# Block diagonals of two small layers prepared during layer L0 and kept in DRAM, and softmax weights computed ahead of the add for x3

### What does this kernel compute?

```python
x = x + _L0_cond_ref(x, W_gate, W_up, W_down, A_gate, B_gate, A_up, B_up, A_down, B_down, itok_B_2_6, 0)
x = x + _L1_cond_ref(x, itok_B_0_15, L1_cond_weights)
x = x + _L2_cond_ref(x, itok_B_0_7, L2_cond_W, L2_cond_Wr, L2_cond_A, L2_cond_B)
x = x + _L3_cond_ref(x, L3_cond_weights, itok_B_0_15)

# L0: silu(gate) * up, then down (512 -> 1376 -> 512), each with a rank 16 adapter picked by batch
# L1 and L3: a 32x32 channel mix picked by batch
W = weights[condition]
return jnp.einsum('bct,bcd->bdt', x, W)
# L2
base = jnp.einsum('btd,od->bto', x, W)
logits = jnp.einsum('btd,ed->bte', x, Wr) + bias[:, None, :]      # bias: 5 at the batch's own id
topw, topi = jax.lax.top_k(logits, 2)
weights = jax.nn.softmax(topw, axis=-1)
gates = jnp.sum(jax.nn.one_hot(topi, E, dtype=weights.dtype) * weights[..., None], axis=-2)
h = jnp.einsum('btd,erd->bter', x, A)
return base + 2.0 * jnp.einsum('bter,bte,eor->bto', h, gates, B)
```

### What does the change do?

The block diagonals of all 16 tiles are made in steps 9 to 25 of L0: GpSimd multiplies, ScalarE casts the high part, GpSimd subtracts for the low part, and a DMA stores both parts (256 KB a tile) in DRAM. The first eight are loaded in the last two steps of L0, the others in the tail when L3 has freed their buffer, of which there are now eight instead of six. ScalarE and GpSimd no longer make them in the tail. In ScalarE's order the high part of x1 of tile 0 now stands ahead of the casts of L2's weights. VectorE's `route_gates` is split: its first three instructions (the softmax weights from the exponential) become `route_weights`, which for tiles 1 to 14 stands ahead of `add_x3`, while the gates and `hg` stay behind it.

```diff
+        bd_scratch = nc.dram_tensor("bd13", [NT, P, 4 * P], F32, kind="Internal").ap()
-BD = 6
+BD = 8
...
+            def store_bd(t):
+                sp.wait_ge(s_bdlo, t + 1)
+                sp.dma_start(bd_scratch[t, :, :], bd_hl13[:].bitcast(F32).rearrange("p a m n -> p (a m n)")).then_inc(s_bdout, 16)
+
+            def load_bd(t):
+                sp.wait_ge(s_bdout, 16 * (t + 1))
+                if t >= BD:
+                    sp.wait_ge(s_l3, t - BD + 1)
+                sp.dma_start(bd13_hl[:, t % BD, :, :, :].bitcast(F32).rearrange("p a m n -> p (a m n)"),
+                             bd_scratch[t, :, :]).then_inc(s_bdin[t % BD], 16)
...
+                if 0 <= s - W13_FIRST - 2 < NT:
+                    store_bd(s - W13_FIRST - 2)
...
+                    for t in range(3):
+                        load_bd(t)
                 if s == STEPS - 1:
                     sp.wait_ge(s_gu, chunk_done(1))
                     sp.dma_start(w2_parts(HC)[0], b2).then_inc(s_w[HC], 16)
+                    for t in range(3, BD):
+                        load_bd(t)
...
             for t in range(4, NT + 5):
                 if t < NT:
                     load_tile(t)
+                if BD <= t < NT:
+                    load_bd(t)
...
             for s in range(-1, STEPS):
                 for job in gathers(s):
                     gather_item(job)
-                if s == STEPS - 2:
-                    block_diagonals(0)
-                    block_diagonals(1)
+                t = s - W13_FIRST - 2
+                if 0 <= t < NT:
+                    low_bd(t)
+                if 0 <= t + 1 < NT:
+                    block_diagonals(t + 1)
                 if s == STEPS - 1:
-                    lows(0)
-                    lows(1)
-            block_diagonals(2)
-            lows(2)
+                    low_x1(0)
+                    low_x1(1)
+            low_x1(2)
             for t in range(3, NT + 4):
-                if t < NT:
-                    block_diagonals(t)
                 if 4 <= t < NT + 3:
                     low_x3(t - 4)
                 if t < NT:
-                    lows(t)
+                    low_x1(t)
...
+                if 0 <= s - W13_FIRST - 1 < NT:
+                    high_bd(s - W13_FIRST - 1)
                 if s == STEPS - 2:
+                    high_x1(0)
                     for n in range(HC):
                         high_w2(n)
-                    highs(0)
...
                 if i + 3 < NT:
-                    highs(i + 3)
+                    high_x1(i + 3)
...
-            def route_gates(t):
-
-                _, _, _, e, e1, w0, w1, ids, g0, g1 = routing_parts(t)
+            def route_weights(t):
+
+                _, _, _, e, e1, w0, w1, _, _, _ = routing_parts(t)
                 ve.wait_ge(s_exp, t + 1)
                 link(ve.tensor_scalar(e1, e, 1.0, 1.0 / SCALING, ALU.add, ALU.mult))
                 link(ve.reciprocal(w0, e1))
                 link(ve.tensor_tensor(w1, w0, e, ALU.mult))
+
+            def route_gates(t):
+
+                _, _, _, _, _, w0, w1, ids, g0, g1 = routing_parts(t)
                 ve.tensor_scalar(g0, const("iota"), ids[:, 0:1], w0, ALU.is_equal, ALU.mult)
...
                 if 1 <= i and i + 1 < NT:
                     low_x2t(i + 1)
+                if 1 <= i < NT - 1:
+                    route_weights(i)
                 if 1 <= i <= NT:
                     add_x3(i - 1)
...
             def l1(t):
                 pe.wait_ge(s_x1lo, t + 1)
+                pe.wait_ge(s_bdin[t % BD], 16 * (t // BD + 1))
```

More of the change, by code:

```diff
@@ L282, in bass_conditioned_residual_chain @@
         idx_ch = sb("idx_ch", [NT], U32)
-        w13_raw = sb("w13_raw", [NT, 2 * CH])
         x_scratch = nc.dram_tensor("x_after_l0", [ROWS, H], F32, kind="Internal").ap()
+        bd_scratch = nc.dram_tensor("bd13", [NT, P, 4 * P], F32, kind="Internal").ap()
         def const(name):
@@ L320, in bass_conditioned_residual_chain @@
         x_res = sb("x_res", [2, H], F32, mem_a)
+        w13_raw = sb("w13_raw", [2, 2 * CH], F32, mem_a)
+        bd_raw = sb("bd_raw", [2, P], F32, mem_a)
+        bd_hl13 = sb("bd_hl13", [2, 2, P], F32R, mem_a)
         mem_a.close()
@@ L336, in bass_conditioned_residual_chain @@
         x2 = sb("x2", [3, H])
-        bd_raw = sb("bd_raw", [2, 2, P])
         lang5 = sb("lang5", [NT, EXPERTS])
         order = sb("order", [2, EXPERTS], U32)
+        bd13_hl = sb("bd13_hl", [BD, 2, 2, P], F32R)
         x1_hl = sb("x1_hl", [2, 2, H], F32R)
-        bd13_hl = sb("bd13_hl", [BD, 2, 2, P], F32R)
         b2_hl, b2_raw = sb_raw("b2_hl", [2, H])
@@ L411, in bass_conditioned_residual_chain @@
         s_w = [sem(f"s_w{c}") for c in range(HC + 1)]
-        s_w13 = sem("s_w13")
+        s_w13 = [sem(f"s_w13_{i}") for i in range(2)]
+        s_bdout = sem("s_bdout")
+        s_bdin = [sem(f"s_bdin{i}") for i in range(BD)]
         s_x1in = [sem(f"s_x1in{i}") for i in range(2)]
@@ L673, in gather_item, with low_bd, low_x1 @@
                         pool.wait_ge(s_idx, N_IDX)
-                    gather(w13_raw[:, t, :], w13, idx_ch[:, t:t + 1], s_w13)
+                    if t >= 2:
+                        pool.wait_ge(s_bd, t - 1)
+                    gather(w13_raw[:, t % 2, :], w13, idx_ch[:, t:t + 1], s_w13[t % 2])
             def block_diagonals(t):
[L678 to L682, removed]
+                pool.wait_ge(s_w13[t % 2], 16 * (t // 2 + 1))
+                if t >= 1:
+                    pool.wait_ge(s_bdlo, t)
                 for m in range(2):
                     ins = pool.tensor_tensor(
-                        bd_raw[:, t % 2, m, :].rearrange("p (b d) -> p b d", b=TB),
-                        w13_raw[:, t, m * CH:(m + 1) * CH].unsqueeze(1).to_broadcast([P, TB, CH]),
+                        bd_raw[:, m, :].rearrange("p (b d) -> p b d", b=TB),
+                        w13_raw[:, t % 2, m * CH:(m + 1) * CH].unsqueeze(1).to_broadcast([P, TB, CH]),
                         const("is_ch").unsqueeze(2).to_broadcast([P, TB, CH]), ALU.mult)
                 ins.then_inc(s_bd, 1)
-            def lows(t):
+            def low_bd(t):
                 pool.wait_ge(s_bdhi, t + 1)
-                pool.tensor_tensor(bd13_hl[:, t % BD, 1, :, :], bd_raw[:, t % 2, :, :],
-                                   bd13_hl[:, t % BD, 0, :, :].bitcast(F32), ALU.subtract).then_inc(s_bdlo, 1)
+                pool.tensor_tensor(bd_hl13[:, 1, :, :], bd_raw[:], bd_hl13[:, 0, :, :].bitcast(F32),
+                                   ALU.subtract).then_inc(s_bdlo, 1)
+            def low_x1(t):
                 pool.wait_ge(s_x1hi, t + 1)
@@ L812, in exponential, with high_bd, high_x1 @@
                 sc.activation(route[:, t % 2, 17:18], route[:, t % 2, 16:17], ACT.Exp, scale=-1.0).then_inc(s_exp, 1)
-            def highs(t):
+            def high_bd(t):
+                sc.wait_ge(s_bd, t + 1)
+                if t >= 1:
+                    sc.wait_ge(s_bdout, 16 * t)
+                sc.copy(bd_hl13[:, 0, :, :], bd_raw[:]).then_inc(s_bdhi, 1)
+            def high_x1(t):
                 if t == 0:
                     sc.wait_ge(s_gu, chunk_done(1))
[L817 to L820, removed]
                 sc.wait_ge(s_x1in[t % 2], 16 * (t // 2 + 1))
@@ L833, in _ @@
                     if job == ("gate", STEPS - 1):
-                        highs(1)
+                        high_x1(1)
                     if job == ("td", NT - 1):
-                        highs(2)
+                        high_x1(2)
                         high_w2(HC)
@@ L1083, in _ @@
                     low_x2t(0)
+            route_weights(0)
             route_gates(0)
```

### What does the profiler show before the change?

The page is one execution under the profiler, slowest core; times in us unless marked ns, Lnnn a source line. Parts: engine busy times, 40 slices in busy tenths (PEclk is TensorE's granted clock), DMA queues, the critical chain, the costliest instruction groups (busy, mean ns, idle before and its releaser), DMA issues.

```text
span 593.0 us, 8737 instructions
## 1 busy us (share of the span) xinstructions
PE 570.9 (96%) x3371; PEld 511.9 (86%) x3371; DVE 319.9 (54%) x697; ACT 204.6 (35%) x413; POOL 217.6 (37%) x227
## 2 busy tenths in 40 slices
PE   5979999999999999999999999999999998999996
PEld 5768998988989898989898989898989887989895
DVE  4886353434344444443434444344444668889987
ACT  4764242323323233232332323333232533334331
POOL 5431143435252525131323223232322434556631
PEclk9999999999999999999999999999999999999999
DMA  8982334333332424242424233333334310232211
GB/s 272 369 292 82 107 114 119 111 107 122 95 132 85 139 77 138 75 135 74 135 75 134 78 132 94 116 110 115 99 107 154 119 54 19 84 96 72 72 71 72
DMA packets 30281, 68.99 MB, mean 116 GB/s; under 512 B 4704, under 2 KB 9120, under 8 KB 30240
## 3 DMA queue, kind: packets, MB, share of 16 engines
q0 software_dynamic: 10752, 37.23, 19.9%
q1 hardware_dynamic: 19344, 31.17, 16.0%
q10 hardware_dynamic: 144, 0.03, 0.0%
HBM read 60.03 MB, written 8.39 MB: 115 GB/s over the span
## 4 chain that ended last, share of the span: by engine, by line
PE 80%; DVE 12%; issue 3%; ACT 2%; POOL 1%; DMA 1%; POOLq 0%; SPq 0%; another core or an unknown queue 0%; DVEq 0%; ACTq 0%
PE gu_ps L1113 12%; PE gu_ps L1115 12%; PE gu_ps L1114 12%; PE down_ps L1113 7%; PE down_ps L1114 7%; PE down_ps L1115 7%; PE gu_ps L1120 3%; PE gu_ps L1121 3%; PE act_t L1183 3%; PE l_ps L1113 3%; PE l_ps L1115 3%; PE l_ps L1114 2%; DVE route L1012 2%; DVE w_sb L901 2%; DVE x L1030 2%
## 5 line engine op out<-in xcount | busy, mean ns | idle before, releaser
L642 POOL DMA_INDIRECT b_sel_raw<-b_gu,idx_rank x48 | 47.4, 987 | 225.0 <-PE gu_ps L1121 213.3
L1113 PE MATMUL down_ps<-wd_sb,act_hl 128*128 128x288 f32 (+1 forms) x352 | 105.0, 298 | 0.0
L1113 PE MATMUL gu_ps<-w_sb,xt 128*128 128x512 f32 x256 | 104.7, 409 | 0.0
L1114 PE MATMUL down_ps<-wd_sb,act_hl 128*128 128x288 f32 (+1 forms) x352 | 103.7, 295 | 0.0
L1115 PE MATMUL down_ps<-wd_sb,act_hl 128*128 128x288 f32 (+1 forms) x352 | 103.6, 294 | 0.0
L1115 PE MATMUL gu_ps<-w_sb,xt 128*128 128x512 f32 x256 | 100.6, 393 | 0.0
L1114 PE MATMUL gu_ps<-w_sb,xt 128*128 128x512 f32 x256 | 100.2, 392 | 0.0
L642 POOL DMA_INDIRECT a_raw<-a_all,idx_batch x64 | 74.8, 1168 | 58.1 <-DVE wd_sb L901 38.3
L759 ACT CAST act_hl<-act_t 128x256 fp32r<-128x256 f32 (+1 forms) x64 | 27.3, 453 | 141.6 <-PE act_t L1183 138.6
L901 DVE TENSOR_TENSOR act_hl<-act_t,act_hl 128x256 fp32r<-128x256 f32 (+1 forms) x64 | 32.0, 521 | 73.2 <-ACT act_hl L759 73.2
L750 ACT ACTIVATE act<-gu_ps 128x512 f32<-128x512 f32 (+1 forms) x47 | 26.1, 555 | 130.1 <-PE gu_ps L1121 130.1
(11 more groups left out here) (147 smaller groups left out, 1103.6 us busy)
## 6 DMA issues: line engine op xcount, KB each, us to landing
w_sb_raw<-wgu SPq DMA_DIRECT2D x16, 256.0 KB, 10.7
x_res<-x_rows SPq DMA_DIRECT2D x16, 256.0 KB
x_after_l<-x_res SPq DMA_DIRECT2D x16, 256.0 KB
x<-x_after_l SPq DMA_DIRECT2D x16, 256.0 KB, 2.7
xt_raw<-x_t SPq DMA_DIRECT2D x15, 256.0 KB
out<-y SPq DMA_DIRECT2D x15, 256.0 KB, 2.0
wd_sb_raw<-wd SPq DMA_DIRECT2D x10, 256.0 KB, 12.5
w2ra_hl_raw<-w2ra_t SPq DMA_DIRECT2D x4, 324.0 KB, 3.2
```

What stands on the lines that cost most here:

```text
L642: nc.gpsimd.indirect_dma_start(out=dst, out_offset=None, in_=table, in_offset=bass.IndirectOffsetOnAxis(ap=idx, axis=0)).then_inc(s, 16)
L1113: pe.matmul(out_, stationary[0], moving[0], start=start, stop=False, skip_group_check=True)
L1114: pe.matmul(out_, stationary[0], moving[1], start=False, stop=False, skip_group_check=True)
```

### How fast was the old version?

| | |
|---|---|
| time, median of 3 runs | 598.68 us (597.03 to 600.38) |
| the profiled execution, its own time | 594.79 us |
| its span in the trace | 593.0 us |
| TensorE matmul busy | 570.9 us (96%) |
| VectorE busy | 319.9 us (54%) |
| ScalarE busy | 204.6 us (35%) |
| GpSimd busy | 217.6 us (37%) |
| granted TensorE clock | 1.00 |

### What happened to the run time?

The kernel now needs 1.6% less time.

The kernel after the change takes 589.8 us (median of six runs, 589.0 to 590.3); the kernel before 599.3 us (median of six, 597.0 to 601.1). The ratio is 0.984, with a 95% interval of 0.982 to 0.986: 9.5 us faster, about twice the forecast 4.7 us.

A forecast was written before the change was run, and what follows sets the result against it. TensorE was taken to bound both L0 and the tail; waits of 3.5 + 0.7 = 4.2 us plus perhaps 0.5 us as the tail fills gave 598.7 - 4.7 = 594.0 us, range 591.0 to 598.2 us.

The forecast's parts named there:

- the gates' last sum starts before GpSimd and `hg` is ready over 1 us early, so the waits go: Tail, weights ahead of the add: sum starts near 527.41, before GpSimd's low part of x3; TensorE's 3.5 us of waits go.
- 3.5 us of waits and 0.7 us once are what there is to win, with 0.5 us more as the tail fills: Tail: 3.5 us of transpose waits plus 0.7 us at first L1 make 4.2 us, perhaps 0.5 us more from GpSimd's absence.
- The waits of the transpose of `hg`: Tail: TensorE's transpose waits for VectorE, 3.5 us in 11 waits, some 0.32 us each; all expected to go.
- The wait of the first L1 product: Start of the tail: L1 waits 0.7 us once for GpSimd's low part of x1; expected to go.
- The 0.5 us set for the filling of the tail: As the tail fills: GpSimd's absence shortens VectorE's small operations, perhaps 0.5 us more gain.
- work added to GpSimd and ScalarE in L0 should hide: L0: TensorE is busy throughout, GpSimd works a third of it and ScalarE less, so added work there costs nothing.
- the rival that this would cost 12.3 us: L0: GpSimd's products, 0.77 us a tile, hold up VectorE and TensorE for 16 tiles; about 606.3 us; slower given 0.05.
- putting 0.5 us ahead of the add is not felt: Tail: weights ahead delay the add for x3 by about 0.2 us only; the next logits product should not feel it.
- their removal from the tail as a small gain of its own: Tail: diagonals gone and x1's cast earlier remove the 0.7 us wait; GpSimd's absence gives perhaps 0.5 us more.

### Why the direction was right and the size half of what came

**The main cause.** In the kernel before, GpSimd's subtraction for the low part of x3 (1.34 us) held up one or two of VectorE's tiny gate instructions (8 columns; the last of them takes 0.17 us when free, 1.15 us when held) in 13 of the 16 tiles of the tail, and TensorE's transpose of `hg` waited for what follows them. Computing the softmax weights ahead of the add for x3 lets these instructions finish before GpSimd starts. Done alone it made the kernel 5.6 us faster (592.4 us against 597.9 us, ratio 0.990); with the block diagonals moved as well the kernel took 589.8 us, against 599.3 us before. That the hold is the cause, and not the order of VectorE's instructions as such, is shown by the kernel before with only that subtraction cut to an eighth of its columns: 592.3 us, with the weights still behind the add, and 6.17 us a tile in the steady part of the tail instead of 6.57 us (one run).

**The step "the gates' last sum starts before GpSimd and `hg` is ready over 1 us early, so the waits go".** Right: the sum takes 0.17 us in all tiles, `hg` starts 1.4 us before the transpose, and the distance of two tiles fell from 6.58 us to 6.22 us.

The Trainium skill, in SBUF — State Buffer, § Who interferes with whom, says that VectorE and GpSimd share one pair of SBUF ports as an exclusive lock, and that a VectorE instruction contends for it if it has two SBUF inputs while GpSimd's reads SBUF, or if it runs in a two-port mode. This case's traces agree: held up were sums and scalar operations with all operands in SBUF (1.15 us and 1.42 us instead of 0.17 us and 0.28 us), while the `hg` product and the adds with one input in PSUM ran through GpSimd's subtractions at their usual 0.29 us and 0.68 us.

**The step "3.5 us of waits and 0.7 us once are what there is to win, with 0.5 us more as the tail fills": this is the step that failed, by its size.** It took the gain from the total of a list of TensorE's waits. Against the trace in which it was read the tail is 7.1 us shorter after the change, and what made it so are the two waits on that list, which cost about twice what it says:

- The waits of the transpose of `hg`, 3.5 us on the list, cost 7.0 us. The list counts a wait from the recorded end of the product ahead. In this trace each of these products is recorded as 0.31 us long, but the next one starts after 0.15 us when nothing holds it. From the start of the product ahead of the transpose to the start of the one behind it, a steady tile took 0.54 us before and 0.18 us after the change: 0.36 us, where the list has 0.15 us. Three more tiles lost 0.30 to 0.37 us with no wait on the list at all.
- The 3.5 us in 11 waits were no even bubble of 0.32 us either. The waits of tiles 0, 1 and 2 are 0.4, 1.0 and 0.7 us, one near the end 0.4 us, and the other seven 0.15 us. From starts the first three cost 2.8 us. In tiles 1 and 2 two of VectorE's instructions were held one after the other, and in tile 0 a weight instruction (0.99 us, after the change 0.52 us).
- The wait of the first L1 product, 0.7 us on the list, cost 0.9 us.
- Of these 7.9 us some 0.8 us was given back: 0.3 us and 0.2 us where TensorE's logits waited for the add for x3 of tile 0 and of tile 13, the rest in small shifts and at the very end.

The 0.5 us set for the filling of the tail has no row of its own; what is won there is in the waits above. Seen by place, the tail became shorter by 1.6 us up to the first `hg`, by 2.8 us over the first two distances (7.1 us each before, 5.3 and 6.2 us after) and by 3.2 us over the nine from tile 2 to 11. The last four distances and the end together became 0.5 us longer.

**The prediction read the shortest of three executions.** It took 4.7 us off the median of 598.7 us, but read the price in an execution of 594.8 us. Two more profiles of the same kernel took 597.6 and 596.6 us, with five and three tiles in which two instructions were held instead of two such tiles, and with 98.0 and 96.8 us between the first and the last `hg` instead of 96.1 us. In the one trace after the change all these distances are 6.2 us but the first (5.3 us) and the last (4.4 us), so 90.4 us, and no gate instruction is held. Its six runs lie within 1.3 us, those of the kernel before within 4 us. Against the execution of 597.6 us the change wins 7.6 us between these two points, with 1.5 us ahead of them and 0.2 us given back: 8.8 us in the tail, of which L0 takes back 1.1 us, as the clock fell for longer in the trace after the change. The executions differ by 7.6 us (597.6 and 590.0 us), the medians by 9.5 us. The 2 us between are in no pair of traces, as none was taken of an execution of 599 us or more, and stay open.

**The step "work added to GpSimd and ScalarE in L0 should hide".** Right, to within 0.01 us over 400 us of L0, though GpSimd's busy time there rose from 33 to 46 us in 100 us. VectorE's did not grow (42.7 and 42.3 us), so the new products do not hold it up there, and the rival that this would cost 12.3 us fell. TensorE also waits for none of the loaded diagonals. The 2 us by which L0 is longer in the trace after the change lie ahead of the new work, where the granted clock was 0.66 in the mean from 35 to 45 us, during and behind some 3.5 us without matmuls; in the first trace of the kernel before it stayed at 1.00 there. Two new profiles of the kernel before show 0.83, and so does one of a kernel with the diagonals moved (the one with the narrow low part of x1), so a fall is no part of the change. The Trainium skill, in TensorE: Matmul & The Clock Gate, § Part 1: The HAM clock gate, says that the clock falls to 1.2 GHz when TensorE has been idle. These traces agree but for the first one, where the same idle time left the clock at full.

**The step "putting 0.5 us ahead of the add is not felt".** Right for the steady tail of the whole change, where the logits follow without a wait. It is felt behind the add for x3 of tile 0 and of tile 13 (0.3 and 0.2 us). With the weights moved but the diagonals still made in the tail it is felt in most tiles: GpSimd's low part of x1 came 0.7 us later behind `hg` and held up another tiny instruction (0.84 us instead of 0.16 us), VectorE was full, TensorE's logits came 0.08 us later a tile, and the distance was 6.30 us.

**What the diagonals are worth.** The prediction saw their removal from the tail as a small gain of its own. It is not one: with the diagonals moved alone the kernel took 605.4 us, 7.4 us more than before. The low part of the diagonal (0.73 us) had stood between GpSimd's two long subtractions; without it they followed one another at once and held up two of VectorE's instructions in a row (1.42 and 1.19 us), at 7.7 us a tile, in seven tiles. With the second of these subtractions cut to an eighth, the same kernel took 595.4 us (one run) with no tile of 7.7 us. That a first instruction is held in eight tiles, and not in two to five as before, both kernels share, and its reason is not shown. Only once the weights are ahead of the add does the moving help: 1.5 us up to the first `hg` and 1.2 us between the first and the last, from traces of the two kernels (26.5 + 91.6 us against 25.0 + 90.4 us). How much of the 1.5 us comes from the diagonals and how much from the cast of x1 that was moved ahead with them is not shown, as no run parts the two.

### What carries over to other kernels?

Where a tiny VectorE instruction takes many times its usual duration, look at what GpSimd runs at that moment: what overlaps decides, not the amount of work, and moving half a microsecond out of the way of a long GpSimd instruction can be worth more than taking work away. Taking work from GpSimd is not always a gain, for the instructions behind it then fall on others. Price such a bubble by the starts of TensorE's products on both sides of it, and by the distance from tile to tile at every tile, the first ones too, in more than one execution. The total of a list of waits was half of the price here.

### What did the runs show of the hardware?

- A VectorE instruction may be held although its record starts first: in the second trace of the kernel before a gate instruction starts at 528.49 us and GpSimd's subtraction at 528.59 us, and it still took 1.44 us, to within 0.03 us of GpSimd's end. In the first trace, with the same 0.10 us between the two (527.66 and 527.76 us), it took 0.28 us. Over three traces of the kernel before and two of kernels with the diagonals moved and the weights behind the add, the instruction was held all ten times that GpSimd's record starts 0.03 to 0.05 us behind its own, 16 times of 57 at 0.09 to 0.10 us, and in none of the three at 0.38 us. What decides it at 0.1 us the records do not show.
- One and the same kernel showed two tile distances, 6.6 and 7.2 us, in different numbers in three executions.
- A wait of TensorE in the list is shorter than what it costs: products recorded as 0.31 us long start every 0.15 us, and a listed wait of 0.15 us moved everything behind it by 0.36 us.
- Any of GpSimd's subtractions does it: that of 128x512 (1.3 us) and that of 128x256 (0.73 us) both held the sum up until they ended.
